# A transformer layer on one core: batches prepared two ahead instead of three, transposes issued later, operand loads issued in blocks

## The chip, the cores and the metric

The kernel runs on one core of one Trainium2 chip. The metric is device time in microseconds (us), measured over whole executions of the program; a profile is one further look at a single execution, with the start and the length of every instruction. A core has five engines that this text names: TensorE (PE, matrix products; its weight loads are shown apart, as PEld), VectorE (DVE), ScalarE (ACT), GpSimd (POOL) and SyncE (SP), which here does nothing but issue DMA transfers. The engines run their own instruction lists in order and meet only at semaphores. SBUF is the memory that all engines read, PSUM the one that TensorE writes, HBM the memory outside the core.

## What is computed

One pre-norm layer in float32: attention with relative positions, then a gated feed-forward block. The input has 16 batches of 512 rows of 128 numbers.

```python
x = x + attn(_layernorm(x))       # E=128, H=16 heads of HD=8, MAX_REL=20
x = x + ffn(_layernorm(x))        # HIDDEN=384

# attn
q, k, v = (proj(W, b) for each)   # (B, H, S, HD)
idx = clip(pos[None, :] - pos[:, None], -20, 20) + 20
attn1 = einsum('bhqd,bhkd->bhqk', q, k)
attn2 = einsum('bhqd,qkd->bhqk', q, rel_k[idx])
attn = softmax((attn1 + attn2) / sqrt(8), axis=-1)
w1 = einsum('bhqk,bhkd->bhqd', attn, v)
w2 = einsum('bhqk,qkd->bhqd', attn, rel_v[idx])
out = (w1 + w2).transpose(0, 2, 1, 3).reshape(B, S, E) @ Wo.T + bo

# ffn, weights are int32 times 1/127
h = silu(x @ wg.T) * (x @ wu.T)
out = h @ wd.T
```

## The kernel before

The program has three stages, one after the other, and a short set-up. In all three, each engine has its own list of instructions, written by a function `step(at)` or `unit(at)` that is called for one batch or one query block after the other. Nothing is scheduled by a tool: the order in the code is the order on the engine. `wait_ge` holds the whole engine until a semaphore has reached a count, so everything written behind a wait is late with it. `at.plus(n)` is the same place n batches (or blocks) later, and `at.count(each, extra)` is the count that a semaphore has reached there.

**Project** (`stage_project`, one step per batch, 16 steps). SP loads a batch of x (`load_x`, two buffers). DVE takes its mean and variance (`statistics`, L550), POOL turns them into a scale and a shift (`deviation`, L461, three short dependent operations), ACT applies them (`normalised`, L426, four operations into `a_xn`), PE transposes the rows (L330), ACT copies the transposes from PSUM (`rows`, L402, into `a_xnT`), PE forms q, k and v (`project`, L341 and L347), ACT takes them out (`projected`, L413), and POOL and ACT split q and k into bf16 parts. For bounds on the scores PE also forms `ends` (L355, into `a_pq`) and `relative_terms` (L364), and DVE takes the maxima (L574) of each of four of these. One step of DVE begins with the cast L578, which waits for `ends`. SP sends q, k, v and the bounds to scratch tensors in HBM. Before the change, `load_x`, `statistics` and `deviation` work for the batch three ahead of the step, and `normalised` for the batch two ahead, ahead of `projected` for the next batch.

**Attend** (`stage_attend`, 64 units: a unit is one block of 128 queries with all 16 heads, four units i = 0 to 3 to a batch). A unit has eight parts c = 0 to 7, two for each block of 128 keys. In each part PE forms scores (`scores`: L838, L853, L863), with the row products of the unit two ahead (`row_pair`, L812) among them; DVE takes the row maxima of those (L1046); ACT takes the exponentials of the scores (L1007) into `b_p`; PE multiplies them with the values (`value_products`, L903), with the table of relative values (`relative_values`, L919, into `b_mi`), DVE masks that product (`keep_values`, L1053, into `b_wm`) and PE adds it (`relative_value_sums`, L930). The last key block of a unit and its relative values are taken in the parts c = 0 and 1 of the unit behind it. The bounds of the next unit go through POOL, a transpose and a copy (`guard_copy`, L1013, into `b_mt`) to SP, which writes them into the operand q by two small DMAs (`guard_rows`, L685); PE waits for them at the first scores of that unit.

The q and k operands of the next batch come in by 12 DMAs (`load_score_operands`, L230: three for k and three for q, for each of two halves of the partitions; 1.5 MB), the values and bounds by two (`load_values`, L235 and L236; 384 KB). Before the change SP issues one operand DMA behind each part of unit 0 and of the first half of unit 1, each behind a wait for that part's scores, and the values in unit 2. PE needs the operands at the start of unit 2.

**Output** (`stage_output`, one step per batch, 16 steps). PE transposes the attention rows (`attention_transposes`, L1156, into `c_pa`), ACT copies them (`transposed_attention`, L1220), PE multiplies by Wo (`output_projection`, L1164, into `c_py`), DVE adds x and normalises, PE transposes (`row_transposes`, L1172, into `c_pt`), ACT copies (`transposed_rows`, L1224, into `c_xnT`), PE forms gate and up (L1181, L1182) in three chunks, ACT and DVE make the hidden values, and PE multiplies them by the down weights (`down`, L1189, into `c_po`).

## Time and profile before

| | |
|---|---|
| median of 3 runs | 1394.23 us (1390.34 to 1394.59) |
| the profiled execution | 1390.34 us |
| its span, first to last instruction | 1388.4 us |
| mean granted clock of TensorE | 0.968 |
| busy PE, PEld, DVE, ACT, POOL | 91%, 68%, 69%, 55%, 40% |
| project stage | 10 to about 167 us |
| attend stage | about 168 to 1218 us |
| output stage | about 1218 to 1388 us |
| DMA | 79.08 MB, mean 57 GB/s |

The busy share is that of the whole span; the three stages have different limits. A time in brackets behind an instruction is how long its engine sat idle before it, and what ended that. `x4` behind a line means four instructions of the same form, shown as one row whose length is that of all four; because neighbours overlap by some tenths of a microsecond, starts are the safer thing to compare. "issue" is idle time for which the profile shows no cause.

### The profile page before, as it was taken

The numbers are of one execution on the slowest core, as the hardware profiler recorded it, in microseconds if no ns is written. First come the engines' busy times: TensorE is split into PE (matmuls) and PEld (weight loads), VectorE is DVE, ScalarE is ACT, GpSimd is POOL, SyncE is SP. The second block draws the span as 40 slices with busy tenths as digits, with TensorE's granted clock in tenths as the row PEclk, the third lists the DMA queues.
The fourth block names the chain that finished last, engine by engine and source line by source line (L and its number), as shares of the span: only waits on it lengthen the run. The fifth ranks groups of instructions, "written<-read, shape, count | busy, mean of one in ns | idle before, by whom it ended". The sixth has DMA issues, their size and how long they took to land. (4 is left out here: it accounts for less than half of the span.)

```text
span 1388.4 us, 67673 instructions
## 1 busy us (share of the span) xinstructions
PE 1266.2 (91%) x30680; PEld 937.6 (68%) x30688; DVE 951.2 (69%) x1844; ACT 757.5 (55%) x1413; POOL 551.2 (40%) x983
## 2 busy tenths in 40 slices
PE   4376669999999999999999999999999999979998
PEld 2254437777777777777777777777777777756766
DVE  6499877766766767766767676676776776146664
ACT  4376426565655656655556565565665565623232
POOL 4376623433435343434344343534343543122221
PEclk9689859999999999999999999999999999989999
DMA  4545420111010212011111101011211110113231
GB/s 126 141 167 174 171 59 8 43 32 53 25 55 24 51 31 58 26 49 41 34 48 30 54 20 54 26 49 32 56 37 38 44 31 11 41 40 91 70 92 46
DMA packets 101541, 79.08 MB, mean 57 GB/s; under 512 B 13256, under 2 KB 97032, under 8 KB 101256
## 3 DMA queue, kind: packets, MB, share of 16 engines
q1 hardware_dynamic: 101256, 74.77, 18.3%
q8 instruction: 242, 3.96, 1.2%
q14 instruction: 43, 0.35, 0.1%
HBM read 45.90 MB, written 27.26 MB: 53 GB/s over the span
## 5 line engine op out<-in xcount | busy, mean ns | idle before, releaser
L1046 DVE TENSOR_REDUCE b_mx<-b_a 128x1 f32<-128x512 f32 x1024 | 659.1, 686 | 284.0 <-PE b_a L812 278.3
L1007 ACT ACTIVATE b_p<-b_s 128x512 f32<-128x512 f32 x1024 | 569.8, 595 | 405.9 <-PE b_s L853 311.1
L903 PE MATMUL b_pv<-b_p,vg 128*16 128x128 f32 x8192 | 289.9, 275 | 2.2 <-issue 2.1
L776 POOL TENSOR_TENSOR qd<-q,one 48x512 bf16<-48x512 bf16 x256 | 266.1, 1040 | 30.1 <-POOLq L286 5.3
L753 POOL TENSOR_TENSOR b_np<-vg,one 128x16 bf16<-128x16 f32 x192 | 39.1, 264 | 564.8 <-DVE b_mx L1046 554.0
L853 PE MATMUL b_s<-qd,z 112*128 112x32 bf16 (+1 forms) x6016 | 248.8, 189 | 2.6 <-issue 2.6
L812 PE MATMUL b_a<-k,q 48*128 48x512 bf16 x1024 | 203.1, 393 | 28.2 <-DVE b_mx L1046 12.7
L853 PEld LDWEIGHTS b_s<-qd,z 112*128 112x128 bf16 x6016 | 206.0, 99 | 12.6 <-issue 2.7
L903 PEld LDWEIGHTS b_pv<-b_p,vg 128*16 128x16 f32 x8192 | 196.9, 96 | 25.2 <-issue 4.2
L838 PE MATMUL b_s<-q,k 54*128 54x64 bf16 (+3 forms) x4608 | 187.5, 201 | 4.3 <-issue 1.1
L838 PEld LDWEIGHTS b_s<-q,k 54*128 54x128 bf16 (+1 forms) x4608 | 126.2, 95 | 91.6 <-PE b_s L838 29.5
L812 PEld LDWEIGHTS b_a<-k,q 48*128 48x128 bf16 x1024 | 49.7, 94 | 96.0 <-issue 34.8
L863 PE MATMUL b_s<-q,k 118*128 118x64 bf16 x2048 | 104.4, 195 | 0.0
L863 PEld LDWEIGHTS b_s<-q,k 118*128 118x128 bf16 x2048 | 77.1, 99 | 29.4 <-issue 29.3
L919 PE MATMUL b_mi<-b_p,tvd 128*32 128x64 f32 x4096 | 70.9, 221 | 1.9 <-issue 1.9
L930 PE MATMUL b_pv<-b_wm,red 128*16 128x128 f32 x2048 | 68.5, 274 | 2.5 <-DVE b_wm L1053 2.5
L919 PEld LDWEIGHTS b_mi<-b_p,tvd 128*32 128x32 f32 x4096 | 60.4, 110 | 6.7 <-issue 2.1
L364 PE MATMUL a_pr<-relbd,a_parts 128*128 128x320 bf16 x128 | 29.8, 316 | 37.3 <-DVE a_gr L574 37.3
L1235 ACT ACTIVATE c_sg<-c_pg 128x512 f32<-128x512 f32 x48 | 28.7, 598 | 55.3 <-PE c_pg L1181 55.3
L1053 DVE TENSOR_TENSOR b_wm<-b_mi,wmask 128x512 f32<-128x512 f32 x64 | 43.6, 682 | 19.6 <-PE b_mi L919 19.6
L930 PEld LDWEIGHTS b_pv<-b_wm,red 128*16 128x16 f32 x2048 | 50.4, 96 | 7.1 <-DVE b_wm L1053 4.8
L364 PEld LDWEIGHTS a_pr<-relbd,a_parts 128*128 128x128 bf16 x128 | 11.9, 112 | 63.1 <-DVE a_gr L574 53.9
(125 smaller groups left out, 1321.5 us busy)
## 6 DMA issues: line engine op xcount, KB each, us to landing
x<-in_x SPq DMA_DIRECT2D x32, 256.0 KB, 3.2
scratch_qop<-a_parts SPq DMA_DIRECT2D x16, 384.0 KB, 2.5
scratch_kop<-a_parts SPq DMA_DIRECT2D x16, 384.0 KB, 3.1
k<-scratch_kop SPq DMA_DIRECT2D x32, 192.0 KB
q<-scratch_qop SPq DMA_DIRECT2D x32, 192.0 KB
scratch_v<-a_vr SPq DMA_DIRECT2D x16, 256.0 KB, 3.2
k<-scratch_kop SPq DMA_DIRECT2D x32, 128.0 KB
q<-scratch_qop SPq DMA_DIRECT2D x32, 128.0 KB
```

The lines of the kernel that those rows point to most:

```text
L364: ins = nc.tensor.matmul(PR[t % 2][:, i, 0:H * REL], PB[at.c % 2][:, 0, 0, t * P:(t + 1) * P], k["relbd"][:, i, :], start=True, stop=True)
L776: nc.gpsimd.tensor_tensor(dst, src, one, ALU.mult).then_inc(s["qd_ready"], 1)
L812: nc.tensor.matmul(PA[(n + hp) % NBANK][:, :], Q[p][r, hh, hp, i * P:(i + 1) * P], K[p][r, hh, :], start=True, stop=True).then_inc(s["a_re ...
L838: ins = nc.tensor.matmul(o, lhs, rhs, start=first, stop=True, skip_group_check=True)
L853: ins = nc.tensor.matmul(o, k["z"][0:QROWS, x0:x0 + P], QD[at.c % 2][0:QROWS, heads[0]:heads[-1] + 1, b * QB:(b + 1) * QB], start=False, s ...
L863: nc.tensor.matmul(SC[bank_of(at, 2 * c + n)][:, hh * 64:(hh + 1) * 64], K[p][r, hh, i * P:(i + 1) * P], Q[p][r, hh, :, q0:q0 + 32], start ...
L903: nc.tensor.matmul(PV[32 * a:32 * a + V16, g * P:(g + 1) * P], v[:, 0 if t <= i else 1, t, h, :], PR[at.c % 2][:, t, h, :], start=(t == 0 ...
L919: ins = nc.tensor.matmul(MI[r0:r0 + WB * HD, grp * H * WB:(grp + 1) * H * WB], tab[:, q0 * HD:(q0 + WB) * HD], PR[at.c % 2][:, t, :, qb * ...
L930: ins = nc.tensor.matmul(o, k["red"][:, b, :], w, start=False, stop=True, skip_group_check=True)
L1007: nc.scalar.activation(out, src, ACT.Exp, scale=SCALE).then_inc(s["p_ready"], 1)
L1046: nc.vector.tensor_reduce(MX[v.c % 2][:, h:h + 1], PA[(n + hp) % NBANK][:, :], AX_X, ALU.max, negate=True).then_inc(s["a_used"], 1)
L1053: nc.vector.tensor_tensor(WM[:, :, :, :].rearrange("p g h q -> p (g h) q"), MI[:, :].rearrange("p (n q) -> p n q", q=WB), bc(k["wmask"][:, ...
```

## The change

In the project stage `load_x`, `statistics` and `deviation` now work for the batch two ahead, where they worked three ahead, and ACT takes `projected` of the next batch before `normalised` of the batch two ahead, where it took it behind. In the attend stage PE takes the last value products of the unit before in part 0 and its relative values in part 1, where it was the other way round; one wait of `relative_values` is gone. SP issues the operand loads in blocks of three behind a single wait, and the values between them in unit 0. In the output stage PE takes the attention transposes of the batch two ahead at the end of the step, behind the row transposes, where they stood between the gate and up products and the down products; ACT takes the two copies in that order too.

```diff
@@ stage_project, sync
-            for n, (dst, src) in enumerate(late):
+            for dst, src in late:
                 sp.dma_start(dst, src).then_inc(s["late"], 16)
-                if n == 9:
-                    sp.wait_ge(s["xn"], 1)
-                    load_x(at0(2))
             def step(at):
-                if at.plus(3).exists():
-                    sp.wait_ge(s["xn"], at.count(1, 2))
-                    load_x(at.plus(3))
+                if at.plus(2).exists():
+                    sp.wait_ge(s["xn"], at.count(1, 1))
+                    load_x(at.plus(2))
@@ stage_project, scalar
                 part(at, 1, 2, pk).then_inc(s["ksplit"], 1)
+                if at.plus(1).exists():
+                    projected(at.plus(1))
                 if at.plus(2).exists():
                     normalised(at.plus(2))
-                if at.plus(1).exists():
-                    projected(at.plus(1))
@@ stage_project, gpsimd and vector: deviation and statistics
-            for b in range(3):
+            for b in range(2):
-                if at.plus(3).exists():
-                    statistics(at.plus(3))
+                if at.plus(2).exists():
+                    statistics(at.plus(2))
@@ stage_attend, sync
-                def chunk(c):
-                    sp.wait_ge(s["s_ready"], at.count(NSR, 2 * c + 1))
-                if ahead:
-                    for c in range(3):
-                        chunk(c)
-                        operands(first, range(c + SUB * i, c + SUB * i + 1))
+                if ahead and i == 0:
+                    sp.wait_ge(s["s_ready"], at.count(NSR))
+                    operands(first, range(0, 3))
+                if ahead and i == 1:
+                    operands(first, range(9, 12))
                 if at.plus(1).exists():
                     guard_rows(at.plus(1))
-                if ahead:
-                    for c in range(3, (SUB, NLOAD - SUB)[i]):
-                        chunk(c)
-                        operands(first, range(c + SUB * i, c + SUB * i + 1))
-                if i == 2 and at.since(T) and at.plus(T).exists():
+                if ahead and i == 0:
+                    operands(first, range(3, 6))
+                    sp.wait_ge(s["w_ready"], at.count(1))
                     load_values(sp, k, d, at.it * 2 + at.c // T + 1, (at.c // T + 1) % 2)
+                    operands(first, range(6, 9))
@@ stage_attend, tensor
-                pe.wait_ge(s["p_ready"], at.count(UB, 2 * NG * (min(i + 1, T - 1) + 1)))
...
                         if c == 0:
+                            value_products(before, T - 1)
+                        if c == 1:
                             if at.since(2):
                                 pe.wait_ge(s["norm"], at.count(1, -1))
...
                             relative_values(before)
-                        if c == 1:
-                            value_products(before, T - 1)
...
+            value_products(end, T - 1)
             pe.wait_ge(s["norm"], U - 1)
             relative_values(end)
-            value_products(end, T - 1)
@@ stage_attend, scalar
-                    act.wait_ge(s["pv_ready"], at.count(1, -1))
+                    act.wait_ge(s["w_ready"], at.count(1, -1))
@@ stage_output, tensor
                 for c in range(FC):
                     gate_and_up(at, c)
-                if at.plus(2).exists():
-                    attention_transposes(at.plus(2))
                 for c in range(FC):
                     down(at, c)
                 if after.exists():
                     row_transposes(after)
+                if at.plus(2).exists():
+                    attention_transposes(at.plus(2))
@@ stage_output, scalar
+                if at.plus(1).exists():
+                    transposed_rows(at.plus(1))
                 if at.plus(2).exists():
                     transposed_attention(at.plus(2))
-                if at.plus(1).exists():
-                    transposed_rows(at.plus(1))
```

How the rows below are read: line (of its own kernel), operation, tile written and tiles read, shape, count. First PE in one step of the output stage, before.

```order
2721 L1181 MATMUL c_pg<-c_xnT,wg 128x512
2722 L1182 MATMUL c_pu<-c_xnT,wu 128x512
2723 L1156 MATMUL c_pa<-ident,xa 128x128 x4
2724 L1189 MATMUL c_po<-wd,c_hh 128x128 x12
2725 L1172 MATMUL c_pt<-ident,c_xn 128x128 x4
2726 L1164 MATMUL c_py<-wo,c_aT 128x128 x4
2727 L1181 MATMUL c_pg<-c_xnT,wg 128x512
```

The same place of PE in the changed kernel, whose lines are numbered seven lower there.

```order
2720 L1174 MATMUL c_pg<-c_xnT,wg 128x512
2721 L1175 MATMUL c_pu<-c_xnT,wu 128x512
2722 L1182 MATMUL c_po<-wd,c_hh 128x128 x12
2723 L1165 MATMUL c_pt<-ident,c_xn 128x128 x4
2724 L1149 MATMUL c_pa<-ident,xa 128x128 x4
2725 L1157 MATMUL c_py<-wo,c_aT 128x128 x4
2726 L1174 MATMUL c_pg<-c_xnT,wg 128x512
```

The four transposes into `c_pa` now stand directly ahead of the product `c_py` that uses their copy `c_aT`; on ACT the copy into `c_xnT` stands before the copy into `c_aT`. SP around the operand loads of one batch in the attend stage, before, from the end of unit 3 of the batch behind it:

```order
147 L721 DMA scratch_xo<-b_xn 128x128 [waits b_s_norm]
148 L230 DMA k<-scratch_kop 24x8x512 [waits b_s_s_ready]
149 L230 DMA k<-scratch_kop 16x8x512 [waits b_s_s_ready]
150 L230 DMA k<-scratch_kop 8x8x512 [waits b_s_s_ready]
151 L685 DMA q<-b_mt 6x8x128 [waits b_s_mt_copied]
152 L685 DMA q<-b_mt 6x8x128
153 L230 DMA q<-scratch_qop 24x8x512 [waits b_s_s_ready]
154 L230 DMA q<-scratch_qop 16x8x512 [waits b_s_s_ready]
155 L230 DMA q<-scratch_qop 8x8x512 [waits b_s_s_ready]
156 L230 DMA k<-scratch_kop 24x8x512 [waits b_s_s_ready]
157 L230 DMA k<-scratch_kop 16x8x512 [waits b_s_s_ready]
158 L721 DMA scratch_xo<-b_xn 128x128 [waits b_s_norm]
```

The same place of SP in the changed kernel, further on, from the small writes of bounds of unit 1 to those of unit 2:

```order
151 L682 DMA q<-b_mt 6x8x128 [waits b_s_mt_copied]
152 L682 DMA q<-b_mt 6x8x128
153 L230 DMA q<-scratch_qop 24x8x512
154 L230 DMA q<-scratch_qop 16x8x512
155 L230 DMA q<-scratch_qop 8x8x512
156 L235 DMA vr<-scratch_v 128x512 [waits b_s_w_ready]
157 L236 DMA vg<-scratch_guard 128x256
158 L230 DMA k<-scratch_kop 24x8x512
159 L230 DMA k<-scratch_kop 16x8x512
160 L230 DMA k<-scratch_kop 8x8x512
161 L715 DMA scratch_xo<-b_xn 128x128 [waits b_s_norm]
162 L230 DMA q<-scratch_qop 24x8x512
```

The waits for scores are gone but for one ahead of the first k load, the values stand among the operands, and all 14 loads are issued ahead of the bounds of unit 2.

## Rows read from the trace of the kernel before

**Rows 1.** Output stage, one step in order of time (start, length, what, [idle before])
```profile
1296.34 2.84 PE L1189 MATMUL c_po<-wd,c_hh 128*128 128x128 f32 x24
1296.61 0.67 DVE L1271 TENSOR_TENSOR c_hh<-c_sg,c_pu 128x512 f32<-128x512 f32 x1
1299.02 0.60 PE L1172 MATMUL c_pt<-ident,c_xn 128*128 128x128 f32 x4
1299.46 1.06 PE L1164 MATMUL c_py<-wo,c_aT 128*128 128x128 f32 x8
1299.66 0.59 ACT L1224 COPY c_xnT<-c_pt 128x512 f32<-128x512 f32 x1 [2.53 <-PE c_pt L1172]
...
1377.03 1.12 PE L1181 MATMUL c_pg<-c_xnT,wg 128*128 128x512 f32 x2 [0.68 <-ACT c_xnT L1224]
```

**Rows 2.** Attend stage, two ACT copies in order of time, one behind the other
```profile
647.47 0.59 ACT L1019 COPY b_xt<-b_pv 128x512 f32<-128x512 f32 x1
647.95 0.26 ACT L1013 COPY b_mt<-b_mi 96x128 bf16<-96x128 bf16 x1
```

**Rows 3.** Project stage, starts of DVE's steps 6 and 12 to 15, in order of time
```profile
92.78 0.23 DVE L578 CAST a_db<-a_pq 128x64 bf16<-128x64 f32 x1 [0.33 <-PE a_pq L355]
...
141.46 0.20 DVE L578 CAST a_db<-a_pq 128x64 bf16<-128x64 f32 x1
...
146.83 0.28 DVE L201 BATCH_NORM_AGGREGATE a_mv<-a_st 128x2 f32<-128x6 f32 x3
...
148.69 0.22 DVE L578 CAST a_db<-a_pq 128x64 bf16<-128x64 f32 x1
...
155.72 0.22 DVE L578 CAST a_db<-a_pq 128x64 bf16<-128x64 f32 x1 [0.39 <-PE a_pq L355]
...
161.54 0.23 DVE L578 CAST a_db<-a_pq 128x64 bf16<-128x64 f32 x1 [0.76 <-PE a_pq L355]
```

**Rows 4.** Project stage, an early step, all engines in order of time
```profile
29.05 0.28 DVE L201 BATCH_NORM_AGGREGATE a_mv<-a_st 128x2 f32<-128x6 f32 x3
...
29.59 0.96 PE L355 MATMUL a_pq<-relend,a_qf 128*128 128x16 f32 x8
...
30.99 0.20 POOL L469 TENSOR_TENSOR a_shift<-a_less,a_rstd 128x4 f32<-128x4 f32 x1
...
31.30 0.59 ACT L406 COPY a_xnT<-a_pt 128x512 f32<-128x512 f32 x1 [0.55 <-PE a_pt L330]
...
32.36 1.64 ACT L431 ACTIVATE a_xn<-x,a_shift,a_rstd 128x128 f32<-128x128 f32 x4
...
33.17 1.02 PE L341 MATMUL a_pk<-a_xnT,wk 128*128 128x512 f32 x2
```

**Rows 5.** Windows: PE, PEld, DVE, ACT, POOL busy, clock, DMA share, GB/s
```profile
100.00:120.00 20.00, 13.13 (x80) 8.73 (x81) 19.40 (x48) 14.23 (x29) 14.81 (x19) 1.00 0.50 170
209.00:210.00 1.00, 1.00 (x33) 0.76 (x37) 0.51 (x2) 0.07 (x1) 0.75 (x5) 1.00 0.00 0
661.00:662.00 1.00, 1.00 (x16) 0.56 (x13) 0.47 (x2) 0.00 (x0) 0.71 (x1) 0.50 0.17 55
```

**Rows 6.** Attend stage, DMA issues of SP in order of time
```profile
187.20 3.24 SPq L230 DMA_DIRECT2D q<-scratch_qop  x3
...
394.78 2.24 SPq L230 DMA_DIRECT2D q<-scratch_qop  x3
```

**Rows 7.** Attend stage, PE in order of time: a start of unit 2; a stall
```profile
415.82 0.39 PE L812 MATMUL b_a<-k,q 48*128 48x512 bf16 x2
...
658.18 0.32 PE L919 MATMUL b_mi<-b_p,tvd 128*32 128x64 f32 x8 [1.35 <-issue]
```

**Rows 8.** Attend stage, who waited for whom: us in total, times, longest
```profile
PE b_mi L919 <- issue: 3.0, 5, 1.4
PE b_pv L930 <- DVE b_wm L1053: 2.5, 12, 0.2
PEld b_a L812 <- issue: 30.6, 148, 0.2
```

8 lines of the change are left out of this document (4 added, 4 removed).

## The prediction, made before the changed kernel had run

> **What bounds the kernel now.** I read the page's slices first: PE is busy in nearly every slice behind the project stage, so what counts in the attend and output stages is whether an edit makes PE wait; in the project stage it is DVE, busy 19.40 of 20 us with PE at 13.13 [rows 5]. Then the timeline of one step of the output stage: down products, row transposes and output projection follow one another on PE with no idle time in brackets [rows 1]. Last the waits of PE in the attend stage. The largest are "issue" stalls, 3.0 us in 5 in the largest group, and 2.5 us in 12 for the mask [rows 8]: PE is the bound there too, and the end of the run is set by PE in two stages and DVE in one.
>
> **The output stage, PE and ACT.** It removes no work: four transposes move from ahead of the down products to behind the row transposes, and so directly ahead of the product that needs their copy. Let X be the start of the row transposes. Before, output projection starts at X + 0.44 (1299.46 - 1299.02), and ACT has long had the attention copy; its copy of the row transposes starts at X + 0.64 (1299.66) beside that product [rows 1]. After, PE does the attention transposes at X + 0.44 (four of the same form, so 0.44 until the next start). ACT must first copy the rows, from X + 0.64. Its next copy can start 0.48 later, as two copies in a row do (647.95 - 647.47, the first of 128x512 from PSUM) [rows 2], so at X + 1.12, when the transposes have ended (X + 0.44 + 0.60 = X + 1.04). It takes 0.59, and PE starts some 0.05 behind it: X + 1.76. PE therefore starts the projection 1.76 - 0.44 = 1.32 us later behind X, and X itself comes 0.44 sooner because the transposes no longer stand ahead: a step grows by 0.88 us. The tail of the run shows the same picture with one copy: where nothing stands between row transposes and the next product, PE waits 0.68 us for it [rows 1].
> The transposes covered something ahead of the down products too: the third hidden chunk (DVE, 1296.61 + 0.67 = 1297.28). Down products start at 1296.34 and the third chunk is wanted after two thirds of the 2.68 us to X, at 1298.13; 0.44 sooner is 1297.69, still later, so nothing there. Steps with a batch two ahead: 14. Term: 14 x 0.88 = +12.3 us. Ends: if the copy starts with the transposes' end and the wait is as in the tail, 14 x 0.68 = +9.5; if DVE or the third chunk adds 0.2 us a step, +15.
>
> **The project stage.** It removes one set of statistics at the start, where DVE waits for data anyway, and adds it at step 13. `load_x` stands in the same place of SP's list and is read in the same place of DVE's step, so the load has as long as before. What goes is slack: `normalised` of batch b now depends on statistics taken in the step directly ahead of its use. The chain from the end of those statistics, with the durations of an early step [rows 4]: 29.33 to the shift at 31.19, 1.86; four applications 1.64 plus 0.04; row transposes 0.60 (the form of rows 1) plus 0.04 to ACT; from the start of `a_xnT` (31.30) to the end of k's product (33.17 + 1.02 = 34.19), 2.89; one more relative term, about 0.2; v's product, 1.06 (the form of `c_py` in rows 1); `ends`, 0.96; steps between, 0.1. Together 9.4 us until DVE can start the step after the next. The statistics end 147.11 - 141.46 = 5.65 us into a step [rows 3], so two steps must take at least 15.05 us, 7.5 each. Steps 6 to 11 took 8.1 us on average ((141.46 - 92.78) / 6) and hide it. At the end: step 14 can't start before 147.11 + 9.4 = 156.5, against 155.72 (DVE, with the added statistics in step 13, gets to about the same point plus 0.3: 156.8); step 15 not before 148.69 + 5.65 + 9.4 = 163.7, against 161.54 [rows 3]. That is +2.2 us at the stage's end. ACT's new order makes `normalised` stand behind `projected`; both end by the time the shift is there, so it costs nothing of its own. Ends: 0 if the late steps' shorter casts give it back; +8 if the chain costs 0.6 us in each of 13 steps. Term: +2.2.
>
> **The attend stage, PE and DVE.** The swap keeps all work. Value products and relative values both take 1.0 to 1.4 us, and each stands behind scores. The mask starts one part later, ahead of it DVE has finished its two maxima, and before it is wanted PE does another part's scores. In 12 units it was 0.2 late before [rows 8]; I find it equally late now. In the last unit the mask (0.67, the form of `c_hh` in rows 1) stands between the two products uncovered: +0.7. Ends: -2.5 (all those waits gone), +7 (0.1 in each of 64). The wait that ScalarE changes is for something a whole unit old either way: nothing. Term: +0.7.
>
> **The attend stage, SP.** Behind SP's waits are the bounds of the next unit, which PE needs at its first scores, and the operands, which PE needs at unit 2. Bounds of unit 1 are now issued with less ahead of them. Bounds of unit 2 come behind all 14 loads. The longest such burst in the trace is that at the stage's start: from the first q load at 187.20 to an idle DMA in the window from 209 [rows 5, 6], 21.8 us, with the same 11 loads (and no others large). In a batch of the middle the q loads start at 394.78 [rows 6], so all is there by 416.6 at the latest; unit 2 started at 415.82 [rows 7]. So the upper bound is a wait of 0.8 us in each of 14 batches, 11 us; the lower is nothing, since in the stage's middle DMA has less beside it. I take +2, nearer to nothing, since the bytes are the same; ends -5 (the stalls gone, with some clock) and +18 (11 for the late operands, 7 for a stall of 0.5 in each batch).
> The Trainium skill (DMA: Bandwidth & Descriptors, "Queues, rings and completion order") has each DMA engine take turns between the queues that have work, one packet at a time. By that a fetch of instructions is no later behind a long row of loads than behind a short one, the term would be 0 and the sum 2 us less. That loads and stalls stand together at 658 speaks against relying on it.
>
> **Sum.** 12.3 + 2.2 + 0.7 + 2 = +17.2 us. The profiled execution took 1390.34 us, of which 1.9 us lie outside its span; with the change 1407.5. It was the lowest of three; their median is 3.9 us higher, so 1411.4 for a median, and I predict 1411. A measurement of this kernel tells about 0.3%, 4.2 us, from no change.
>
> **Rivals.**
> The burst decides. Operands or bounds for unit 2 come 0.8 us late in each of 14 batches (11.2 us), against the 2 in the sum: +26.4, about 1421. For it: all 14 loads stand ahead of the bounds of unit 2. Against it: no wait of PE for a DMA is among the large ones before, and the q loads have 21 us. It decides from a burst longer than 21.0 us.
> The project chain binds everywhere. 13 steps x 0.6 = 7.8 in place of 2.2: +22.8, about 1417. For it: 7.5 us per step is close to what DVE takes. Against: steps 6 to 11 took 8.1 on average.
> The output stage loses its clock. Behind the stall of 1.35 us that ended at 658.18 the clock was at 0.50 in the window at 661, some 3.5 us on [rows 5, 7], so about 1.8 us were lost. If each of 14 gaps did so: +25, in all +42, about 1436. Against it: in the window from 100 to 120 PE idles a third of the time at a granted clock of 1.00 [rows 5], and the new gap is 0.7 us in a step of about ten (16 steps in 170 us). The Trainium skill (TensorE: Matmul & The Clock Gate, "Part 1: The HAM clock gate") says that activity keeps the full clock and idleness returns it to half; gaps this short among dense products should keep it by that.
> Not slower. PE's weight loads sit at "issue" for 30.6 us in 148 places, 0.21 each, at the row products that follow a wait [rows 8]. If it is the waits that cost it and the one removed per unit gives it back, 64 x 0.21 = 13.4 us come off: +3.8, about 1398, within what can't be told from no change. Against it: no such gap is listed of any size ahead of the relative values, where the removed wait stood. It decides only if every unit gives it back.
>
> **Chances.** The forecast (1404 to 1415) 0.60; the burst 0.16; the project chain 0.09; the clock 0.04; not slower 0.07; something unseen 0.04. The range: down to 1401, which leaves the not-slower case out, and up to 1427, which takes in burst and chain together. Slower by over 0.3%: 0.92; within: 0.06; faster: 0.02.
>
> **What would show it.** Output stage: each step 0.9 us longer, a wait of `c_py` for ACT's `c_aT` of about 0.7 us, 14 times, and the copies one behind the other. Project stage: DVE waiting for `a_pq` at the last two or three steps, 2 us in all, and nothing in the middle. Attend stage: unit starts at the same distance; a wait of PE for a DMA `q` at unit 2 would show the burst; more or longer "issue" stalls the fetches. I am wrong if the output steps keep their length, or if the attend stage moves by more than 5 us either way.

## The result, and the profile after

The changed kernel takes 1429.71 us (median of 4 runs, 1427.07 to 1430.37) against 1392.28 us for the kernel before (4 runs, 1388.69 to 1394.59). The ratio is 1.0268, with a 95% interval of 1.0239 to 1.0298: 37 us slower. The prediction was 1411, with a range up to 1427. The direction was right, the size was not.

From the page of the profile after (span; granted clock in 40 slices, in tenths; the queue that brings instructions, with its transfers and MB):

```profile
span 1426.0 us, 67609 instructions
PEclk9689859999999999999999999999999999989999
q8 instruction: 242, 3.96, 1.2%
```

The span grew by 37.6 us (1388.4 to 1426.0). I split it at two marks that both kernels have: ACT's copies into `b_mt` (one per attend unit, 64 of them) and into `c_xnT` (one per output step, 16 of them).

| stretch | before | after | difference | predicted |
|---|---|---|---|---|
| start to first `b_mt` copy (project) | 182.97 | 189.98 | +7.0 | +2.2 |
| first to last `b_mt` copy (attend) | 1006.9 | 1023.1 | +16.1 | +2.7 with the next row |
| last `b_mt` copy to first `c_xnT` copy | 40.85 | 42.54 | +1.7 | |
| first to last `c_xnT` copy (output) | 145.65 | 158.37 | +12.7 | +12.3 |

The waits of PE after (total us, times, longest):

```profile
PE a_pt L327 <- ACT a_xn L428: 39.1, 15, 15.5
PE c_py L1157 <- ACT c_aT L1213: 10.8, 15, 0.7
PE b_mi L912 <- issue: 9.9, 11, 1.7
PE b_pv L923 <- DVE b_wm L1046: 5.2, 17, 0.8
PE b_s L832 <- issue: 3.3, 2, 1.7
```

The second row is the output stage's predicted wait. The third answers to 3.0 us in 5 places in [rows 8] and has tripled; the fourth answers to 2.5 us in 12. The first is new in its count: 15 waits, one of them long at the start (15.5 us, which the kernel before has too) and 14 of up to 2.3 us. They stand in place of waits for DVE, of which the kernel before has 16 in its project stage and the changed one 3 (20.0 us, of which one of 18.4). The row of the kernel before:

```profile
PE a_pr L364 <- DVE a_gr L574: 37.3, 16, 17.5
```

No wait of PE for a DMA of `q` is among them.

**Output, one step in order of time** (start, length, what, [idle before]), which answers to [rows 1]:

```profile
1325.92 2.84 PE L1182 MATMUL c_po<-wd,c_hh 128*128 128x128 f32 x24
1328.60 0.60 PE L1165 MATMUL c_pt<-ident,c_xn 128*128 128x128 f32 x4
1329.03 0.60 PE L1149 MATMUL c_pa<-ident,xa 128*128 128x128 f32 x4
1329.23 0.59 ACT L1217 COPY c_xnT<-c_pt 128x512 f32<-128x512 f32 x1 [3.38 <-PE c_pt L1165]
1329.72 0.59 ACT L1213 COPY c_aT<-c_pa 128x512 f32<-128x512 f32 x1
1330.36 1.16 PE L1157 MATMUL c_py<-wo,c_aT 128*128 128x128 f32 x8 [0.73 <-ACT c_aT L1213]
```

X is 1328.60. The projection starts at X + 1.76, exactly where the prediction put it (1330.36 - 1328.60), behind two copies 0.49 apart. The starts of `c_xnT`'s copies lie 10.59 us apart where they lay 9.65 apart: +0.94 a step against 0.88 predicted.

**Project, late steps in order of time** (answers to [rows 3, 4]):

```profile
144.29 1.64 ACT L428 ACTIVATE a_xn<-x,a_shift,a_rstd 128x128 f32<-128x128 f32 x4
150.91 0.20 POOL L466 TENSOR_TENSOR a_shift<-a_less,a_rstd 128x4 f32<-128x4 f32 x1
151.25 0.69 ACT L408 ACTIVATE a_parts<-a_pk,bk 128x512 bf16<-128x512 f32 x1
151.78 0.23 DVE L575 CAST a_db<-a_pq 128x64 bf16<-128x64 f32 x1 [0.85 <-PE a_pq L352]
151.83 1.64 ACT L428 ACTIVATE a_xn<-x,a_shift,a_rstd 128x128 f32<-128x128 f32 x4
153.52 0.66 PE L327 MATMUL a_pt<-ident,a_xn 128*128 128x128 f32 x4 [1.50 <-ACT a_xn L428]
154.85 2.02 PE L338 MATMUL a_pq<-a_xnT,wq 128*128 128x512 f32 x2 [0.19 <-ACT a_xnT L403]
161.01 0.23 DVE L575 CAST a_db<-a_pq 128x64 bf16<-128x64 f32 x1
```

The shift is done at 151.11, but ACT stands in `projected` of the next batch and applies it only at 151.83. PE waits 1.50 us for it. The product behind it then takes 2.02 us where the same form took 1.13 one step earlier at full clock (147.31), and this step of DVE lasts 9.23 us (161.01 - 151.78); the steps around it last 7.54. At full clock the step is 7.54, and the prediction had 7.5, but it is not the predicted chain that sets it. From 144.29 to 151.83, ACT goes once round without waiting for the shift: `a_xn`, PE's transposes of it, the copy `a_xnT`, the products, their copies, and `a_xn` again, 7.54 us later. The shift is there 0.7 to 0.8 us too early to matter. (The predicted chain, from the end of the statistics in the step that ends at 144.24 to DVE's cast at 151.78, took 10.1 us and not 9.4, and the statistics end 4.8 us into their step and not 5.65; the two errors cancel in the sum.) The granted clock is 0.50 around 105, 115, 132 and 156, where the kernel before had it so around 92 alone in that stretch.

**Attend, a batch.** SP's DMA issues in order of time:

```profile
337.41 2.51 SPq L230 DMA_DIRECT2D q<-scratch_qop  x3
339.96 0.45 SPq L235 DMA_DIRECT2D vr<-scratch_v  x1
340.92 2.59 SPq L230 DMA_DIRECT2D k<-scratch_kop  x3
344.03 6.78 SPq L230 DMA_DIRECT2D q<-scratch_qop  x3
```

PE in order of time, beside the last of these:

```profile
345.31 0.65 PE L912 MATMUL b_mi<-b_p,tvd 128*32 128x64 f32 x30
347.67 0.69 PE L912 MATMUL b_mi<-b_p,tvd 128*32 128x64 f32 x33 [1.72 <-issue]
```

Windows of 1 us behind it (PE, PEld, DVE, ACT, POOL busy, granted clock, DMA share, GB/s):

```profile
349.00:350.00 1.00, 1.00 (x32) 1.00 (x32) 1.00 (x3) 0.17 (x1) 0.27 (x1) 0.75 0.20 68
350.00:351.00 1.00, 1.00 (x29) 0.92 (x30) 0.57 (x1) 0.68 (x2) 0.00 (x0) 0.50 0.14 48
```

PE stops in the middle of a run of products of one form (30 of them, then 33) and waits for nothing that the profile shows. Some 2 us later the clock is at 0.50. The distance from the `b_mt` copy of unit 1 to that of unit 2 is 17.60 us here, and 14.57 in the last batch, which loads nothing and has no stall: 1.72 of the 3.0 are the stall, and the other 1.3 I put down to the clock. Such a stall stands in that stretch of nearly every batch. Over the whole attend stage I add up PE's "issue" stalls of 0.25 us or more: 8.6 us in 12 places before, 17.8 in 15 after. The clock falls to 0.50 in four windows of that stage, behind the stalls at 347.67, 412.80, 543.79 and 936.49, and in one before. With the mask's 2.7 us this is 9.2 + 3 x 1.3 + 2.7 = 15.8 of the 16.1 us by which the stage grew.

```
PE starts again   stall   fetch starts   lands     behind the one before   lag
 347.67           1.72    344.54         346.14    6.87                    1.53
 412.80           1.65    409.84         411.11    7.79                    1.69
 543.79           1.63    540.91         542.47    8.27                    1.32
 742.85           2.14    740.18         741.35    5.59                    1.50
 869.68           1.69    866.87         868.04    8.56                    1.64
 936.49           1.62    933.63         935.13    7.04                    1.36
```

A count settles whose instructions they are. Number PE's instructions through the trace of the changed kernel, those of its sequencer too: 61953, which is 256.0 to each of the 242 transfers. From one of the 15 stalls to the next the number grows by 3585, 3585, 3839, 3584, 3840 and so on: 3 to 15 times 256, to within one instruction in all 14 cases. In the kernel before the 12 stalls lie 8 to 29 times 256 apart, to within one as well. PE's gaps with another cause are spread over all places of a block. So the stalls are PE at the first instruction of a new block of 256, waiting for that block, and it was fetched late.

The late ones also stand beside data. In the 4.3 us ahead of each of the 15 fetches after, 343 to 834 KB of data moved, 647 on the mean, and 114 ahead of the other fetches of the stage. Before it was 338 against 144 on the mean, and one of the 12 had none at all ahead of it. Whether the data is what delays them was the question of most experiments.

### The profile page after: what moved, and what is told of

The parts are those of the page before. It is cut to its first block and busy times, and to the rows that moved or that the text cites. A ratio compares the mean times of both kernels' runs of the same rounds, so it can differ in the third digit from the quotient of the medians.

```text
span 1426.0 us, 67609 instructions
## 1 busy us (share of the span) xinstructions
PE 1281.4 (90%) x30680; PEld 941.6 (66%) x30688; DVE 948.1 (66%) x1844; ACT 758.8 (53%) x1413; POOL 550.8 (39%) x983
## 5 line engine op out<-in xcount | busy, mean ns | idle before, releaser
L897 PE MATMUL b_pv<-b_p,vg 128*16 128x128 f32 x8192 | 286.8, 275 | 0.0
L912 PE MATMUL b_mi<-b_p,tvd 128*32 128x64 f32 x4096 | 74.4, 223 | 7.2 <-issue 7.1
L912 PEld LDWEIGHTS b_mi<-b_p,tvd 128*32 128x32 f32 x4096 | 62.4, 111 | 13.4 <-issue 8.6
L571 DVE TENSOR_REDUCE a_gr<-a_pr 128x16 f32<-128x640 f32 x64 | 51.1, 813 | 5.9 <-PE a_pr L361 5.8
L208 POOL TENSOR_TENSOR c_std<-c_mv,eps 128x4 f32<-128x4 f32 x16 | 3.2, 202 | 123.3 <-DVE c_mv L201 123.3
## 6 DMA issues: line engine op xcount, KB each, us to landing
x<-in_x SPq DMA_DIRECT2D x32, 256.0 KB, 3.1
scratch_v<-a_vr SPq DMA_DIRECT2D x16, 256.0 KB, 3.2
```

Of the source, the lines that this page charges most:

```text
L571: nc.vector.tensor_reduce(gr[:, t, :], PR[t % 2][:, :, 0:H * REL].rearrange("p c (h r) -> p h c r", h=H), AX_XY, ALU.max).then_inc(s["relm ...
L897: nc.tensor.matmul(PV[32 * a:32 * a + V16, g * P:(g + 1) * P], v[:, 0 if t <= i else 1, t, h, :], PR[at.c % 2][:, t, h, :], start=(t == 0 ...
L912: ins = nc.tensor.matmul(MI[r0:r0 + WB * HD, grp * H * WB:(grp + 1) * H * WB], tab[:, q0 * HD:(q0 + WB) * HD], PR[at.c % 2][:, t, :, qb * ...
```

## Experiments: each part alone

All ratios are to the kernel before, run on the same chip in the same rounds; microseconds are the ratio's distance from 1 times 1392.

**Output stage alone.** TensorE's and ScalarE's edit of `stage_output` as in the change, the rest as before.

> The kernel before with the change's output stage alone (both sides, TensorE and ScalarE). If the output stage's growth is its own, 14 steps of 0.9 us: +12 to +13 us on the kernel before, steps of 10.6 us in place of 9.65, TensorE waiting 0.7 us for the attention copy in each, and project and attend as before to within 1 us. The rival, that the output stage is longer because it enters later or at another clock: under +6 us.

Measured: 1.0099 (1.0075 to 1.0124), +13.8 us. Steps of 10.59 us; PE waits for `c_aT` 10.8 us in 15 places, as after. Attend has no edit here and yet took 1012.8 us where it took 1006.9 before. With the same instructions in attend, eight of the runs below lie between 1006.5 and 1014.0, with 7.6 to 12.7 us of stalls in those I added up. A single trace of that stage is good to some 4 us either way; the ratios rest on more runs.

**Project stage alone.**

> The kernel before with the change's project stage alone (two batches ahead, and ScalarE's new order). Theory: the chain from statistics to the step after the next binds from about step 9, and TensorE's gaps beside it drop the clock to half in one or two steps; the stage ends 7 us later (first guard copy at about 190 in place of 183), +7 us in all, nothing lost or gained behind it. Forecast on record: +2.2. Rival: what the project stage loses is given back in attend, +0 to +3.

Measured: 1.0062 (1.0039 to 1.0084), +8.6 us. First `b_mt` copy at 191.06. Attend 1006.8: nothing is given back.

**Load blocks alone**, with PE's order as before (so SP waits for the last sums, `pv_ready`, ahead of the values).

> The kernel before with the change's load blocks alone: operand loads in blocks of three, the values in unit 0 (behind the last sums of the batch before). TensorE's order as in the kernel before. Theory (the blocks cause the stalls without a cause in unit 1, one in each batch, and the clock falls behind some): +10 to +14 us, all of it between the guard copies of units 1 and 2 of a batch. Forecast on record: +2. Rival (the swap of TensorE's products makes the attend stage longer): within 2 us of the kernel before.

Measured: 1.0141 (1.0116 to 1.0165), +19.6 us, more than either said. Attend 1026.4 us, stalls 21.7 us in 21 places. Waits of PE:

```profile
PE b_mi L916 <- issue: 7.0, 8, 2.2
PE b_pv L900 <- issue: 4.6, 5, 2.1
PE b_s L850 <- issue: 3.5, 4, 1.1
```

Whatever product PE is at is hit. The distances between copies grew by 13.4 us from unit 1 to 2 and by 6.1 from unit 0 to 1, the two in which the loads run.

**PE's swap alone.**

> The kernel before with the change's order of TensorE in the attend stage alone (last value products ahead of the relative values, one wait fewer, ScalarE's other wait). Theory (the blocks of loads cost the attend stage): +2 to +5 us, from the mask that TensorE waits for in more units and the last unit's 0.7. Rival (the swap costs it): +12 to +17 us. Forecast on record: +0.7.

Measured: 0.9983 (0.9968 to 0.9998), -2.4 us: both were wrong, the sign too, though the interval only just leaves out no change. Waits of PE:

```profile
PE b_pv L929 <- DVE b_wm L1052: 5.2, 17, 0.8
PE b_mi L918 <- issue: 2.4, 5, 0.8
```

The mask costs what it costs in the changed kernel (5.2 us for 2.5), but the stalls fall to 3.9 us in 8 places, and attend to 1001.5. The sum of the four parts is 13.8 + 8.6 + 19.6 - 2.4 = 39.6 us; the whole is 37.3. Within their intervals, 2 to 3 us each, the parts add.

## Experiments: the loads

**The values left in unit 2**, only the operands in blocks.

```diff
-                    sp.wait_ge(s["pv_ready"], at.count(1))
-                    load_values(sp, k, d, ...)
                     operands(first, range(6, 9))
+                if i == 2 and at.since(T) and at.plus(T).exists():
+                    load_values(sp, k, d, ...)
```

> The kernel before with the operand loads in blocks as in the change, and the values left in unit 2 where they were. Against it stands the run of the blocks with the values in unit 0 (+19.6 us on the kernel before). Theory 'narrow loads back to back': the blocks alone do it, the values (2 loads on 16 engines) add little: +13 to +20. Rival 'the values': 384 KB more beside the operands are what delays the fetches: under +6.

Measured: 1.0071 (1.0049 to 1.0093), +9.9 us, between the two theories. Blocks cost 9.9, the values beside them 9.7 (with SP's wait for the last sums, which goes with them and was not tried by itself). It isn't the narrow loads alone.

**The changed kernel with loads of q in single slots.**

```diff
+        if name == "qop" and n > 1:
+            for j in range(n):
+                r1 = slice(HALF * hp + (slot + j) * HD, HALF * hp + (slot + j + 1) * HD)
+                ...
+                sp.dma_start(k["q"][p][r1, :, hp, :], bc(one[part], 0, 1)).then_inc(k["kq_in"][p], 16)
+            continue
```

> The changed kernel, all parts, with each load of q that fills 3 or 2 slots from one broadcast source cut into loads of one slot of 64 KB (6 per half in place of 3; same bytes, same places in the blocks). The stall of about 1.5 us in each unit 1 goes or falls under 0.4, the windows at half clock in the middle of attend too: sum of stalls from 17.8 to under 6 us, 10 to 15 us off, 1415 to 1420. Rival 'bytes': what counts is that 1.5 MB come at once; more loads change nothing: 1428 to 1432.

Measured: 1.0164 (1.0134 to 1.0194), 14.5 us less than the changed kernel. Attend 1009.7, stalls 9.8 us in 16. The gain came; the stalls fell by half and not to under 6. A load of q moves at a DMA share of 0.20 and then 0.14 (the windows above), some 3 and 2 of 16 engines. The Trainium skill (DMA: Bandwidth & Descriptors, "Why a DMA increments its semaphore by 16 and not by 1") has a DMA run on as many engines, up to 16, as divide the slowest dimension of both sides; by that rule it is 3, 2 and 8 engines for a source of 3, 2 or 1 slots of 8 rows. The shares agree for the first two; no window here shows the third.

**Single slots at the old places, with the swap.**

> The kernel before with two edits: the swap of TensorE's products (alone: -2.4 us) and the loads of q in pieces of one slot at their old places. Theory 'narrow loads': the sum of stalls in attend, 8.6 us before and 3.9 with the swap alone, falls under 2.5; -3 to -6 us on the kernel before. Rival: with one load behind each part there was no harm to take away, and more loads only cost SyncE: -2.4 as the swap alone, or less.

Measured: 1.0064 (1.0042 to 1.0086), 11 us more than the swap alone where the theory had less. Attend 1017.3, stalls 14.6 us in 13, up to 2.9 each. "Narrow loads" as the cause falls as it stood.

**Single slots at the old places, nothing else.**

> The kernel before with the loads of q in pieces of one slot at their old places and nothing else (in two pairs with the swap this cost 14 to 17 us, while in the blocks of the changed kernel it gave 15 back). Theory 'the form': with one load behind each part the wider pieces disturb TensorE's fetches with any order of its products: +10 to +17 us. Theory 'the phase': the swap and the spread together move the fetches onto the loads; without the swap: -4 to +4.

Measured: 1.0023 (1.0004 to 1.0041), +3.2 us. That is not all harm done in attend: single slots also shorten the row of loads of batch 0 in the project stage, SP comes to the x of batch 5 at 52.89 in place of 54.86, and the first `b_mt` copy is at 178.67, 4.3 us sooner. (With the swap it is 3.3 us sooner, 179.47 for 182.77.) So in attend the single slots cost about 7.5 us with one order of PE's products and about 15 with the other. The traces say the same in the rough: attend takes 1016.1 us here, with 13.3 us of stalls in 12, up to 2.9 each. They do harm by themselves when they come one at a time; the order of the products changes how much. That the phase (which fetch meets which load) matters fits this; it doesn't show how.

**The changed kernel without loads of q, then without loads of k**, for batches from 2 on.

```diff
+        if batch > 1 and name in ("qop",):
+            continue
```

> The changed kernel without the loads of q for the batches from 2 on (768 KB a batch; the products then read old q; nothing else is left out). Open is what in the blocks makes TensorE's instructions late: the wide loads (k, values) or the narrow ones (q, 2 or 3 engines at a time and 3 us long). Theory 'q': the stalls of unit 1 go: sum in attend from 17.8 to under 4, 12 to 18 us under the changed kernel's 1429.7. Rival 'any load': half of the bytes gone takes half of the stalls: 1420 to 1425. Rival 'no load': the stalls come from TensorE's own list, and stay: 1428 to 1432.

> The changed kernel without the loads of k for the batches from 2 on (768 KB a batch; the products then read old k). Theory 'q': little changes, 1425 to 1431. Rival 'k': the wide loads fill all engines for a short time and the fetch waits behind them: sum of stalls under 6, 1413 to 1419. Rival 'any load': 1420 to 1425.

Nothing else is left out; the products then work on old rows. Measured: without q 1.0128 (1.0109 to 1.0146), 19.5 us less than the changed kernel; attend 1002.8, stalls 5.4 us in 10, none over 0.87.

Without k 1.0176 (1.0156 to 1.0196), 12.8 us less; attend 1010.0, stalls 9.7 in 12, up to 1.68. The two add up to 32 us, more than the 20 us that the blocks had added: either half of the operands' bytes takes away most of the harm, and q more than k. The stalls don't come from PE's list alone, which is the same in all three. They come with the transfers beside the fetch. That it is the mere number of SP's issues, which also falls here, is spoken against by the single slots: more issues for the same bytes, and 14.5 us less. A reading that fits is that PE has some instructions in hand, and that it takes both loads for a fetch to be late by much more. That a late fetch sits behind packets of q on an engine that both use would explain the larger part of q, but the trace doesn't say which engine a packet ran on, so it stays a guess.

## Experiments: the project stage

**ScalarE's order alone**, all else three ahead as before.

> The kernel before with ScalarE's new order in the project stage alone: the copies of q, k and v of the next batch ahead of the application of scale and shift for the batch two ahead; all still three ahead elsewhere. Theory 'order': PE's transposes then wait some 1.5 us for a_xn in each step, as in the run with the statistics moved, and the gap brings the clock to half in some steps: +2 to +5 us. Theory 'depth alone': with the shift there long before, the order costs nothing: -1.5 to +1.5.

Measured: 1.0042 (1.0022 to 1.0062), +5.9 us, though the shift is there long before. Among PE's waits in the project stage is:

```profile
PE a_pt L330 <- ACT a_xn L431: 19.2, 13, 1.5
```

PE in order of time at one of them:

```profile
160.65 0.66 PE L330 MATMUL a_pt<-ident,a_xn 128*128 128x128 f32 x4 [1.50 <-ACT a_xn L431]
161.99 1.71 PE L341 MATMUL a_pq<-a_xnT,wq 128*128 128x512 f32 x2 [0.19 <-ACT a_xnT L406]
```

Without an edit in depth the gap of 1.50 us is there, 13 times up to that, and the slow product behind it. Three steps of DVE last 9.2 to 9.4 us. And here, with all work three ahead, the step of 7.54 us is there too:

```profile
151.42 1.64 ACT L431 ACTIVATE a_xn<-x,a_shift,a_rstd 128x128 f32<-128x128 f32 x4
154.65 0.20 POOL L469 TENSOR_TENSOR a_shift<-a_less,a_rstd 128x4 f32<-128x4 f32 x1
158.96 1.64 ACT L431 ACTIVATE a_xn<-x,a_shift,a_rstd 128x128 f32<-128x128 f32 x4
```

From one `a_xn` to the next it is 7.54 us, and the shift is ready 4 us ahead. So 7.54 us is what the new order asks of a step at full clock, whatever the depth.

**The depth alone**, ScalarE's order as before.

> The kernel before with x, statistics, scale and shift two batches ahead as in the change, and ScalarE in the order of the kernel before (the other half of the project stage's edit; ScalarE's order alone gave +5.9 us, both together +8.6). Theory 'order': the chain from the statistics is not what costs; -1 to +3 us. Theory 'chain': in this order ScalarE waits for the shift ahead of the copies of q, k and v, steps last at least 7.5 us as the prediction has it, and the copies are late too: +5 us or more.

Measured: 1.0360 (1.0335 to 1.0386), +50 us. Waits of ACT and of PE:

```profile
ACT a_xn L428 <- POOL a_shift L466: 74.4, 15, 21.6
PE a_pq L352 <- ACT a_parts L408: 44.5, 7, 21.6
```

ACT in order of time:

```profile
136.97 1.65 ACT L428 ACTIVATE a_xn<-x,a_shift,a_rstd 128x128 f32<-128x128 f32 x4 [4.22 <-POOL a_shift L466]
138.53 0.67 ACT L408 ACTIVATE a_parts<-a_pq,bq 128x512 bf16<-128x512 f32 x1
```

ACT waits for the shift with the copies of the next batch queued behind it. The next step's statistics come behind those copies, so the loop closes in one step, 10.9 us long (from the fourth to the last but one, DVE's steps are 10.8 to 12.1). The two halves of the project edit are no two costs: the new order pays 5.9 us and is what keeps the depth from costing 50. Together they cost 8.6.

**Statistics at the head of DVE's step**, with ScalarE's new order and then with the old one.

```diff
+                if at.plus(2).exists():
+                    statistics(at.plus(2))
                 dve.wait_ge(s["ends"], at.count(1, 1))
```

> The kernel before with scale and shift for the batch two ahead, as in the change, with ScalarE's new order, but with VectorE's statistics at the head of its step (ahead of the wait for ends) and x loaded one step earlier than in the change, as the kernel before loads it. Theory 'chain': two steps hold the chain from the statistics on; 4.3 us sooner in the step takes the bound from 7.5 to 5.4 us a step, and the stage ends where it does in the kernel before or up to 3 us sooner: -3 to +2. Rival 'order': ScalarE takes the copies of one batch before the application of the next, and that costs it: +5 to +9, as the project stage alone (+8.6).

> Statistics at the head of VectorE's step, scale and shift for the batch two ahead (as in the run that moved the statistics), but ScalarE in the order of the kernel before. That run took as long as the kernel before (0.9998) and its trace still has the wait of TensorE's transposes for a_xn (1.5 us in 14 steps) and windows at half clock at 142 and 159. If the wait comes from ScalarE's order, it goes here, with those windows: first guard copy at 179 to 183 in place of 186.6, and the whole 0 to 4 us under the kernel before. If it comes from the depth, ScalarE now waits for the shift ahead of the copies, and it is 2 to 8 us over it.

Measured: new order 0.9998 (0.9979 to 1.0017), old order 0.9968 (0.9952 to 0.9983), -4.5 us. In the first PE still waits for `a_xn` 1.5 us at a time, and the trace has half clock around 144 and 161. In the second that wait is gone and the first `b_mt` copy comes at 179.03, within the window expected. But the expectation missed two things. ACT waits for the shift in nearly every step (total us, times, longest):

```profile
ACT a_xn L431 <- POOL a_shift L469: 35.8, 15, 13.7
```

And the windows at half clock did not go: they stand around 95, 112, 136 and 153, where PE waits up to 2.7 us for ACT's copies in place of `a_xn`.

Where the time went is seen by DVE's casts: the fourth step, behind the long wait for x, and the sixteenth, twelve steps on.

| kernel | 4th cast | 16th cast | twelve steps |
|---|---|---|---|
| before | 66.76 | 161.54 | 94.8 |
| statistics first, old order | 60.60 | 157.88 | 97.3 |
| new order alone | 67.95 | 168.15 | 100.2 |
| statistics first, new order | 64.59 | 165.47 | 100.9 |
| changed kernel | 67.41 | 168.55 | 101.1 |
| depth alone, old order | 75.26 | 206.29 | 131.0 |

The new order costs 5.4 us of the changed kernel's 6.4 in these steps, and moving the statistics to the head gives almost nothing back there. (The version with both comes out even over all runs; its one trace, of a run 3 us over its median, has the first `b_mt` copy 3.7 us late, so these rows are good to a few us.) Even the version that is faster than the kernel before loses 2.5 us in them. It gains 6.2 ahead of them, where the x of batch 5 is issued at 51.23 in place of 54.86, behind the row of 14 loads that the last experiments take apart.

## Experiments: the output stage, and a faster kernel

**Attention transposes at the end of the step but ahead of the row transposes**, ScalarE in its old order.

> The kernel before with TensorE's attention transposes moved behind the down products, as in the change, but ahead of the row transposes, and ScalarE's copies in the old order. Theory: the 0.9 us a step are the second copy of ScalarE behind the copy of the rows; with the attention copied first it hides beside the row transposes: 0 to +2 us. Rival: the transposes were needed between gate and up and the down products as cover for the hidden values, or cost their own time at the step's end: +8 to +13.

Measured: 1.0044 (1.0026 to 1.0061), +6.1 us: steps of 10.10 us, half of the way. A step in order of time:

```profile
1295.06 0.60 PE L1156 MATMUL c_pa<-ident,xa 128*128 128x128 f32 x4
1295.49 0.60 PE L1172 MATMUL c_pt<-ident,c_xn 128*128 128x128 f32 x4
1295.69 0.58 ACT L1220 COPY c_aT<-c_pa 128x512 f32<-128x512 f32 x1 [3.38 <-PE c_pa L1156]
1296.33 1.16 PE L1164 MATMUL c_py<-wo,c_aT 128*128 128x128 f32 x8 [0.24 <-ACT c_aT L1220]
```

My expectation forgot that one copy is longer than one set of transposes: from the start of `c_pa` it takes 0.63 to ACT's start, 0.58 for the copy and 0.06 to PE, 1.27 in all, where PE has twice 0.43 to do. That is 0.4, and 0.49 more for the second copy, nearly the whole 0.94. Both halves are latency of ACT's copies; the down products had covered both.

**The operands of batch 0 one piece behind each project step.** This came from a row of the kernel before that the change doesn't touch: SP issues 14 loads in a row in step 1, and the x of batch 5 stands behind them. SP of the kernel before, in order of time:

```profile
38.76 2.26 SPq L230 DMA_DIRECT2D k<-scratch_kop  x3
...
46.15 7.70 SPq L230 DMA_DIRECT2D q<-scratch_qop  x3
...
54.86 0.43 SPq L290 DMA_DIRECT2D x<-in_x  x1
```

DVE's wait for it there (total us, times, longest):

```profile
DVE a_st L197 <- DMA x<-in_x: 23.6, 2, 18.1
```

```diff
-                if at.fixed and at.count() == 1:
-                    sp.wait_ge(out[0], 16 * NOUT)
-                    load_score_operands(sp, k, d, 0, 0)
-                    load_values(sp, k, d, 0, 0)
+                n = at.count() - 2
+                if n == -1:
+                    sp.wait_ge(out[0], 16 * NOUT)
+                if 0 <= n < NLOAD:
+                    load_score_operands(sp, k, d, 0, 0, range(n, n + 1))
+                if n == NLOAD:
+                    load_values(sp, k, d, 0, 0)
```

> The kernel of the run before this one with one edit more: the operands of batch 0 are loaded one piece behind each step of the project stage from step 2 on, where all 14 loads stood in step 1 and held SyncE's list for 16 us (38.8 to 54.8), so that x for batch 5 was issued at 54.9 and VectorE waited 16 us for it. Theory: that wait goes, with the half clock from 48 to 69: -12 to -20 us beside the run without this edit, about 1372. Rival: the set-up's late tables (512 KB and more) fill the queues until then and hold the x anyway: under 5 us.

Measured, on top of swap and single slots: 0.9979 (0.9965 to 0.9993), 13.3 us less than without this edit (1403.07 to 1389.75), as expected; the 1372 that I wrote beside it held no account of the spread loads' cost.

> The kernel before with the loads of batch 0 one piece behind each project step as its only edit. The pair that differs in it gave -13.3 us, so 1380 here. Rival: the loads fall beside TensorE's products in each step and cost there, and the gain of the pair was partly the spread form of q: 1384 to 1390.

Alone: 0.9897 (0.9880 to 0.9913), 1375.0 us. The first load and the x behind it, on SP:

```profile
47.66 0.83 SPq L230 DMA_DIRECT2D k<-scratch_kop  x1
48.53 0.52 SPq L290 DMA_DIRECT2D x<-in_x  x1
```

DVE's wait:

```profile
DVE a_st L197 <- DMA x<-in_x: 8.2, 4, 4.6
```

> The kernel before with what the runs have shown to help: the swap of TensorE's products (alone -2.4 us), scale and shift two ahead with the statistics at the head of VectorE's step and ScalarE's old order (-4.5), and the operands of batch 0 loaded one piece behind each step of the project stage (-13.3 in a pair); the loads of q at their old places and in their old form. If they add: 1372 to 1377, faster than both kernels. If the two edits of the project stage take the same slack: about 1380.

Measured: 0.9880 (0.9863 to 0.9898), 1373.3 us, faster than both kernels, by 17 and 56 us. Its intervals overlap with those of the loads alone, so what the swap and the statistics add on top is not told from nothing here. They gave 2.4 and 4.5 us alone, and the 4.5 came from the wait for x that the spread loads shorten anyway.

## Why the prediction was wrong, point by point

**Output, +12.3: right.** The projection starts at X + 1.76, to the hundredth; the stage grew by 12.7 (13.8 alone). That the transposes cover nothing else ahead of the down products held too.

**Load blocks, +2: the step that failed.** Measured alone +19.6, above even the upper end of 18, and attend as a whole moved by 16.1 us, where the prediction named 5 as its sign of being wrong. The prediction took this term at +2 and named the right mechanism, PE's own instructions fetched late beside q loads, but priced even its upper end at a stall of 0.5 us a batch. The stalls were 1.3 to 2.1 us in nine of the batches, and four brought some 1.3 us of half clock with them. The other part of that upper end, 11 us for late operands, did not happen at all. I weighed the term by bytes ("the bytes are the same"), but what the blocks change is how much moves while one fetch is due. The evidence was at 658.18 in [rows 7]: one stall of 1.35 us beside loads of q and k, with the clock lost behind it. It should have been read as the price of a collision, times how many collisions the blocks make likely: 14 x (1.35 + 1.3) = 37 us as an upper end. What the prediction worked out from the Trainium skill's rule of taking turns by packet (DMA: Bandwidth & Descriptors, "Queues, rings and completion order"), that this term would be 0, missed by the whole 19.6. Whether the engines took turns is not seen in these traces.

**The rivals.** The burst (+26.4) came nearer in number than the forecast by luck alone: in no batch does PE wait for the operands or the bounds of unit 2; they are there in time. The lost clock in the output stage (+42, 1436) came nearest of all to 1429.7, and nothing of its mechanism happened: a gap of 0.73 us in each step left the clock at 1.00.

**Project, +2.2: failed by its term for ScalarE.** That ACT's new order "costs nothing of its own" is the wrong step: alone it costs 5.9. I compared the ends of `projected` and the shift, and not the distance from `a_xn` to PE's transposes, which had been covered by `normalised` standing first. It makes a loop of its own, 7.54 us round at full clock and 9.23 beside a window at half clock, which is there three batches ahead as well. The chain from the statistics, the prediction's own reason for +2.2, binds in neither of the last two steps: the shift is ready 0.7 and 2.3 us before ACT takes it. That both come to 7.5 us a step is chance. In the middle steps ACT does wait for the shift, by 0.6 us at most, so the depth costs little in this order. The project-chain rival (+7.8) came nearest in size, by a mechanism that is not the one seen.

**Swap, +0.7: the sign was wrong.** The mask did cost more, 2.7 us, within the end of +7; but the stalls fell by 4.7, and -2.4 is measured. No stall stood at the removed wait, as the prediction said. Why that order meets fewer late fetches is open. With single-slot loads the same swap costs 5.7 us (1.0064 against 1.0023), so it isn't a gain of the order as such.

**Clock.** In the project stage the changed kernel has four windows at 0.50 between 100 and 160 where the kernel before has none; the prediction had no term for them. Why they come is open. The gaps of 1.5 us ahead of PE's transposes can't be the whole reason: the kernel before has nine gaps of 1.0 to 1.8 us between 97 and 165, all at a clock of 1.00, and the version with the old order and the statistics first has no such wait and three such windows between 100 and 160.

## What to carry to other kernels

Price a burst of DMA by what else must come while it runs: here the engine's own instructions, for which one stall in the old trace is a price and the density of transfers the multiplier. When two engines' lists are reordered, ask of each moved instruction who starts when it ends, not only whether its inputs are there; and measure the halves of such an edit separately, since one may be there to pay for the other (+5.9 and +50, together +8.6). Look down the DMA issuer's list for what stands behind a long row of loads: spreading 14 loads from one step over 13 was worth 14 us. And when a predicted number comes out, look whether the wait that it rests on is in the trace: here 7.5 us a step came out of another loop.

## What was not expected of the hardware

- Instructions are fetched 16 KB at a time, every 4.2 us before and 4.4 after (the medians) in the attend stage. All 27 stalls counted before and after end 1.26 to 1.80 us behind a fetch's landing, and stand a multiple of 256 of PE's instructions apart, to within one. A fetch itself took 1.13 us on the mean in both. The 15 late ones of the changed kernel took 1.38, but above all they started late, 6.6 us behind their forerunners on the mean, where the others of the stage started 4.4 behind theirs.
- Beside dense transfers it can come so late that PE stands still, up to 2.9 us in three of the runs (those with single slots at the old places). Leaving out q or k alone takes 19.5 or 12.8 us off the changed kernel, 32 us together, more than the 20 us that the blocks had added.
- A gap of 0.73 us in each 10.6 us step left the clock at 1.00. In attend it fell to 0.50 behind four stalls of 1.62 to 1.72 us and not behind one of 2.14.
- The same attend code took 1006.5 to 1014.0 us in eight traces besides the first. Whether the shift of the program against its fetches does that is not shown, but parts of a few us there need ratios over many runs.
